# Transfers of 125 rows made as one of 112 rows and one of 13 rows, and broadcasts sent to 128 partitions

### What is the reference?

```python
# layer 1: layer norm, relational graph step, residual
H_all = jnp.einsum('rod,nd->rno', W_rel, xn) + b_rel[:, None, :]       # 16 tables of 625 x 512
msg_to_heads = H_all[rel, tails]
msg_to_tails = H_all[rel + R, heads]
agg = segment_sum(msg_to_heads, heads) + segment_sum(msg_to_tails, tails)
x = x + relu(xn @ W_self.T + b_self + agg)
# layer 2: layer norm, l2 norm, attention against 100 learned slots, two matmuls, residual
qk = einsum('bsghd,blgd->bghsl', q, kc) / sqrt(128)                    # 8 x 16 heads, 625 x 100 scores
z = einsum('bghsl,blgd->bsghd', softmax(qk), vc).reshape(b, s, 16384)
h1 = silu(l2norm(z) * g1 @ wz_w1 + wz_b1)                              # 16384 -> 1024
out = silu(l2norm(h1) * g2 @ wz_w2 + wz_b2)                            # 1024 -> 512
return x + out
```

### What does the change do?

Each transfer of 125 rows (the input, the edge lists, the table blocks, the stash of the first layer's result and its reload, the output) becomes two, of rows 0 to 111 and 112 to 124, in a row on the same queue. The broadcasts `brel`, `brow` and `b2b` are sent to all 128 partitions, of which the first 125 are read. Semaphore counts follow. Nothing of the computation changes.

```diff
+CUTS = ((0, 112), (112, RB))
-    brel = graph.put("brel", [RB, 2, D])
+    brel = graph.put("brel", [128, 2, D])
-    brow = att.put("brow", [RB, UC])
+    brow = att.put("brow", [128, UC])
-    b2b = tail.put("b2b", [RB, D])
+    b2b = tail.put("b2b", [128, D])
...
         for b in range(NB):
-            sp.dma_start(xin[:, b, :], x[b * RB:(b + 1) * RB, :]).then_inc(x_in[b], 16)
+            for lo, hi in CUTS:
+                sp.dma_start(xin[lo:hi, b, :], x[b * RB + lo:b * RB + hi, :]).then_inc(x_in[b], 16)
...
-            sp.dma_start(brel[:, k, :], b_rel[bass.ds(r, 1), :].to_broadcast([RB, D])).then_inc(brel_in[k], 16)
+            sp.dma_start(brel[:, k, :], b_rel[bass.ds(r, 1), :].to_broadcast([128, D])).then_inc(brel_in[k], 16)
...
-            sp.dma_start(ei[:, n, :], a.rearrange("(p t) -> p t", t=ET)).then_inc(S["edges_in"], 16)
+            for lo, hi in CUTS:
+                sp.dma_start(ei[lo:hi, n, :], a[lo * ET:hi * ET].rearrange("(p t) -> p t", t=ET))\
+                    .then_inc(S["edges_in"], 16)
...
-                sp.dma_start(h_table[j // R][row:row + RB, :], hout[:, j % 2, b, :])\
-                    .then_inc(h_saved[j % 2][b], 16)
+                for lo, hi in CUTS:
+                    sp.dma_start(h_table[j // R][row + lo:row + hi, :], hout[lo:hi, j % 2, b, :])\
+                        .then_inc(h_saved[j % 2][b], 16)
...
-        sp.dma_start(x1_stash.rearrange("(b p) d -> p b d", p=RB), x1[:, :, :]).then_inc(S["x1_saved"], 16)
+        stash = x1_stash.rearrange("(b p) d -> p b d", p=RB)
+        for lo, hi in CUTS:
+            sp.dma_start(stash[lo:hi, :, :], x1[lo:hi, :, :]).then_inc(S["x1_saved"], 16)
...
-            sp.dma_start(brow[:, :], bqk_rows[:, bass.ds(v * UC, UC)].to_broadcast([RB, UC]))\
+            sp.dma_start(brow[:, :], bqk_rows[:, bass.ds(v * UC, UC)].to_broadcast([128, UC]))\
...
             sp.wait_ge(S["o_ready"], b + 1)
-            sp.dma_start(out[b * RB:(b + 1) * RB, :], o[:, b, :]).then_inc(S["out_done"], 16)
-        sp.wait_ge(S["out_done"], 16 * NB)
+            for lo, hi in CUTS:
+                sp.dma_start(out[b * RB + lo:b * RB + hi, :], o[lo:hi, b, :]).then_inc(S["out_done"], 16)
+        sp.wait_ge(S["out_done"], 32 * NB)
...
-                dve.wait_ge(h_saved[k][b], 16 * (j // 2))
-            dve.tensor_tensor(hout[:, k, b, :], ps[0:RB, 5 + n % 3, :], brel[:, k, :], ALU.add)\
+                dve.wait_ge(h_saved[k][b], 32 * (j // 2))
+            dve.tensor_tensor(hout[:, k, b, :], ps[0:RB, 5 + n % 3, :], brel[0:RB, k, :], ALU.add)\
```

More of the change, by code:

```diff
@@ L422, in _ @@
         sp.wait_ge(S["h_mm"], HO * (U - 1) + HH)
-        sp.dma_start(b2b[:, :], b2.to_broadcast([RB, D])).then_inc(S["fin_in"], 16)
-        sp.wait_ge(S["x1_saved"], 16)
-        sp.dma_start(x1r[:, :, :], x1_stash.rearrange("(b p) d -> p b d", p=RB)).then_inc(S["fin_in"], 16)
+        sp.dma_start(b2b[:, :], b2.to_broadcast([128, D])).then_inc(S["fin_in"], 16)
+        sp.wait_ge(S["x1_saved"], 32)
+        for lo, hi in CUTS:
+            sp.dma_start(x1r[lo:hi, :, :], stash[lo:hi, :, :]).then_inc(S["fin_in"], 16)
         for b in range(NB):
             sp.wait_ge(S["o_ready"], b + 1)
-            sp.dma_start(out[b * RB:(b + 1) * RB, :], o[:, b, :]).then_inc(S["out_done"], 16)
-        sp.wait_ge(S["out_done"], 16 * NB)
+            for lo, hi in CUTS:
+                sp.dma_start(out[b * RB + lo:b * RB + hi, :], o[lo:hi, b, :]).then_inc(S["out_done"], 16)
+        sp.wait_ge(S["out_done"], 32 * NB)
     @block.gpsimd
@@ L456, in _ @@
                            base=-1, pattern=[[1, EP]], channel_multiplier=-1).then_inc(S["consts"], 1)
-        pool.wait_ge(S["edges_in"], 48)
+        pool.wait_ge(S["edges_in"], 96)
         for n in range(2):
@@ L501, in _ @@
                 for b in range(NB):
-                    pool.wait_ge(h_saved[k][b], 16 * (R // 2) * (d + 1))
+                    pool.wait_ge(h_saved[k][b], 32 * (R // 2) * (d + 1))
             for n in range(MD):
@@ L523, in _ @@
         pool.wait_ge(S["lm_mm"], 1)
-        pool.wait_ge(S["x1_saved"], 16)
+        pool.wait_ge(S["x1_saved"], 32)
         for a in (at_h, at_l):
@@ L678, in _ @@
             hi_p(0, kb)
-        act.wait_ge(S["x1_saved"], 16)
+        act.wait_ge(S["x1_saved"], 32)
         def unit_step(v, k):
@@ L786, in _ @@
         for b in range(NB):
-            dve.wait_ge(x_in[b], 16)
+            dve.wait_ge(x_in[b], 32)
             ins = dve.bn_stats(stat[:, b, :], xin[:, b, :])
@@ L1040, in _ @@
             lo_p(0, kb)
-        dve.wait_ge(S["x1_saved"], 16)
+        dve.wait_ge(S["x1_saved"], 32)
         def add_h(v, n):
@@ L1062, in softmax @@
                 dve.wait_ge(S["score_mm"], q + 1)
-                dve.tensor_tensor(prob[:, j % SR, :], ps[0:RB, j % 2, 0:UC], brow[:, :], ALU.add)\
+                dve.tensor_tensor(prob[:, j % SR, :], ps[0:RB, j % 2, 0:UC], brow[0:RB, :], ALU.add)\
                     .then_inc(S["biased"], 1)
@@ L1181, in _ @@
         link(dve.tensor_scalar(hrn[:, :], hrn[:, :], float(F2) ** 0.5, None, ALU.mult))
-        dve.wait_ge(S["fin_in"], 32)
+        dve.wait_ge(S["fin_in"], 48)
         for b in range(NB):
@@ L1185, in _ @@
             dve.scalar_tensor_tensor(out=o[:, b, :], in0=ps[0:RB, OB[b], :], scalar=hrn[:, b:b + 1],
-                                     in1=b2b[:, :], op0=ALU.mult, op1=ALU.add).then_inc(S["o_sh"], 1)
+                                     in1=b2b[0:RB, :], op0=ALU.mult, op1=ALU.add).then_inc(S["o_sh"], 1)
         for b in range(NB):
```

### What did one profiled run look like?

How to read it: one execution, slowest core, us unless ns; L and a number is a source line. 1 busy time by engine, 2 the same in 40 slices (tenths; PEclk the granted TensorE clock), 3 DMA queues, 4 the chain that set the end, 5 groups by cost and what they waited for, 6 DMA issues and landing times.

```text
span 2128.6 us, 34067 instructions
## 1 busy us (share of the span) xinstructions
PE 2026.0 (95%) x12526; PEld 1891.9 (89%) x12526; DVE 1302.7 (61%) x2386; ACT 714.1 (34%) x1011; POOL 980.4 (46%) x893
## 2 busy tenths in 40 slices
PE   6999998878899999999999999999999999999997
PEld 5877766337799999999999999999999999999995
DVE  5896664664566555565666555556566555556565
ACT  2113333432333333333333333333333333333342
POOL 2564555760444444445444444444444444444444
PEclk9999999658899999999999999999999999999999
DMA  4456765673111112111221112111221112111121
GB/s 146 153 186 238 254 226 163 178 236 112 59 68 68 64 63 83 63 63 63 88 77 67 63 63 83 63 63 63 80 85 67 63 63 77 68 63 63 53 82 42
DMA packets 51063, 208.65 MB, mean 98 GB/s; under 512 B 6172, under 2 KB 10300, under 8 KB 35778
## 3 DMA queue, kind: packets, MB, share of 16 engines
q1 hardware_dynamic: 37730, 164.42, 21.2%
q0 software_dynamic: 13280, 43.53, 6.8%
HBM read 184.83 MB, written 23.09 MB: 98 GB/s over the span
## 4 chain that ended last, share of the span: by engine, by line
PE 82%; DVE 5%; POOL 4%; DMA 4%; issue 2%; ACT 2%; SPq 0%; DVEq 0%; POOLq 0%; ACTq 0%
PE ps L1196 23%; PE ps L1198 23%; PE ps L1197 23%; PE ps L1400 5%; PE ps L1450 3%; DMA msg<-h_table,row_i 3%; POOL tile_val L492 2%; POOL msg L509 2%; PE ps L1269 1%; ACT wr_h L595 1%; DVE msg_l L783 1%; PE ps L1270 1%; DVE wr_l L783 1%; DMA wr_raw<-in_w_rel_t 1%; DVE ht_l L783 0%
## 5 line engine op out<-in xcount | busy, mean ns | idle before, releaser
L1196 PE MATMUL ps<-z_h,w_h 128*128 128x314 f32 x2048 | 641.2, 313 | 3.8 <-DVE acc L1049 3.8
L1198 PE MATMUL ps<-z_h,w_l 128*128 128x314 f32 x2048 | 630.0, 308 | 0.0
L1197 PE MATMUL ps<-z_l,w_h 128*128 128x314 f32 x2048 | 627.6, 306 | 0.0
L517 POOL TENSOR_TENSOR w_l<-w_raw,w_h 128x512 fp32r<-128x512 f32 x256 | 335.6, 1339 | 223.0 <-ACT w_h L595 218.9
L1196 PEld LDWEIGHTS ps<-z_h,w_h 128*128 128x128 f32 x2048 | 386.4, 189 | 5.9 <-DVE acc L1049 4.0
L1197 PEld LDWEIGHTS ps<-z_l,w_h 128*128 128x128 f32 x2048 | 387.3, 189 | 0.2
L1198 PEld LDWEIGHTS ps<-z_h,w_l 128*128 128x128 f32 x2048 | 385.8, 188 | 0.0
L548 POOL TENSOR_TENSOR prob<-prob,srec 125x400 f32<-125x400 f32 x160 | 136.7, 855 | 503.1 <-DVE srec L1072 503.1
L1049 DVE TENSOR_TENSOR acc<-acc,ps 128x314 f32<-128x314 f32 x512 | 239.2, 477 | 111.9 <-PE ps L1198 111.8
L684 ACT ACTIVATE prob<-prob 125x400 f32<-125x400 f32 x160 | 86.0, 538 | 526.6 <-DVE prob L1068 526.6
L574 POOL TENSOR_TENSOR zacc<-zacc,zsq 128x628 f32<-128x628 f32 x128 | 197.6, 1544 | 140.2 <-ACT zsq L709 140.2
(11 more groups left out here) (223 smaller groups left out, 3458.8 us busy)
## 6 DMA issues: line engine op xcount, KB each, us to landing
w_raw<-in_wz_w SPq DMA_DIRECT2D x64, 1024.0 KB, 4.8
wq_raw<-in_wq_t SPq DMA_DIRECT2D x32, 1024.0 KB, 6.7
h_table<-hout SPq DMA_DIRECT2D x80, 250.0 KB
wr_raw<-in_w_rel_t SPq DMA_DIRECT2D x17, 1024.0 KB, 10.2
brow<-bqk_rows SPq DMA_DIRECT2D x32, 195.3 KB
wkv<-in_w_kv SPq DMA_DIRECT2D x4, 1024.0 KB, 7.8
brel<-in_b_rel SPq DMA_DIRECT2D x16, 250.0 KB
msg<-h_table,row_i POOLq DMA_INDIRECT x166, 4.6
```

The costliest lines, as they stand in the source:

```text
L517: pool.tensor_tensor(w1_l[f][:, h, :], w1_raw[:, h, :], w1_h[f][:, h, :].bitcast(F32), ALU.subtract).then_inc(S["w1_lo"], 1)
L1196: pe.matmul(dst, lh, rh, start=start, stop=False)
L1197: pe.matmul(dst, lh, rl, start=False, stop=False)
L1198: return pe.matmul(dst, ll, rh, start=False, stop=stop)
```

### How fast was the old version?

| | us |
|---|---|
| time, median of 3 (2125.46 to 2140.97) | 2125.76 |
| profiled execution, its own time | 2130.34 |
| span of the profile | 2128.6 |
| PE busy | 2026.0 (95%) |
| DVE busy | 1302.7 (61%) |
| POOL busy | 980.4 (46%) |
| ACT busy | 714.1 (34%) |

### What was expected?

TensorE was taken to bound the kernel nearly everywhere; start 6, first gather 1.5, less crowding and bias row 2, and end 6 sum to 15.5 us saved, so 2110 us, range 2099 to 2119.

### Did it help?

New time over old: 0.9946, so faster.

| | before | after |
|---|---|---|
| time, median (lowest to highest) | 2129.82 us, 20 runs (2125.46 to 2140.97) | 2118.85 us, 20 runs (2114.51 to 2124.98) |
| ratio, 95% interval | 1 | 0.9946 (0.9937 to 0.9955) |
| span of the profiled execution | 2128.6 us | 2118.0 us |
| PE / DVE / ACT / POOL busy | 2026.0 / 1302.7 / 714.1 / 980.4 us | 2025.4 / 1302.5 / 713.8 / 977.8 us |

The kernel is faster by 0.54% (0.45% to 0.63%), that is by 11.5 us of 2129.8 (9.6 to 13.4), reckoned from the ratio; the two medians lie 11.0 us apart. No engine has less to do; it is waiting that went. The loop runs as it did: from the first row transfer `brow` to the last it takes 520.0 to 1982.1 us before and 515.3 to 1977.1 after, 1462.1 and 1461.8.

The account below looks back on a forecast made before the run.

Parts of the forecast that it names:

- within 1%: Whole kernel: time changes by no more than 1% either way, chance 0.72; faster by over 1% had 0.25, slower 0.03.
- the start: Before the first matmul: weights land by about 11 us instead of 17.35, TensorE starts 6 us earlier, and this carries through.
- TensorE bounds the kernel nearly everywhere: Main loop 100.00 of 100 us busy, table stage 59.75 of 60; a transfer's cost counts only where TensorE waits for it.
- the first gather: Last table block before the first gather: half of its 9.50 us landing goes, but TensorE has other work, so 1 to 2 us.
- The output: After the last block is ready: of 10.1 us of output draining, 6 us saved, with ten issues at 0.44 us.
- less crowding and the bias row: While tables and gathers share the DMA engines, and at the bias row ahead of the loop: perhaps 2 us more.
- The way to a slower time: Table weight loads: some 90 additional issues at 0.44 us hold them back, 10 us reaches TensorE, 2136 us; no separate chance given.

### Why was the prediction right, and which terms were off?

Forecast was a gain of 15.5 us to 2110 us, within 2099 to 2119, and "within 1%" as the likeliest. Measured: 2118.85 us, a gain of 11.5 us (9.6 to 13.4). The time is 8.9 us above the forecast and 0.15 us inside the range, so that it fell inside is partly luck. About half of the miss is the base: the kernel before has a median of 2129.8 us over twenty runs, not the 2125.8 of three from which the forecast set out. The rest is the gain, of which the start was taken too large.

**The main cause of the gain** is that a 125-row transfer uses 5 of the 16 DMA engines and one of 112 rows all 16, at the two places where nothing else can hide a transfer: at the start, where TensorE has nothing until input and first weights have landed, and after the last matmul. While 125-row transfers drained, the DMA share stood at 0.33 with 124 to 128 GB/s; with 112 and 13 rows it was 0.79 with 246 GB/s. It is shown by the same change cut at row 115 (115 = 5 x 23): twice the transfers as well, and no gain (ratio 0.9996, 0.9987 to 1.0005), with the drain at the end back at 9.9 us. For the five output blocks the trace has 25 packets under 512 B before, 75 with the cut at 115 and 145 with the cut at 112, which is 5 x 5, 5 x (5 + 10) and 5 x (16 + 13). The Trainium skill, page "DMA: Bandwidth & Descriptors", in the section on why a DMA increments its semaphore by 16, says that the hardware queue takes the largest number up to 16 that divides the slowest dimension on both sides. By that rule 125 and 115 rows get 5 engines, 112 get 16 and 13 get 13; the shares of this case agree (5/16 = 0.31 beside the 0.33 measured).

**TensorE bounds the kernel nearly everywhere, so only the start, the first gather and the end count.** Right. With only the input and the edge lists cut the kernel was 4.7 us faster (2.6 to 6.6), with only the output cut 4.3 us (1.9 to 6.8), with all the rest cut but these 2.8 us (0 to 5.5). The three ratios multiply to 0.9945; the whole change has 0.9946, closer than intervals of some 2 us each way can vouch for. In the loop nothing moved (1462.1 and 1461.8 us from its first row transfer to its last).

**The output: of 10.1 us of draining, 6 us are saved.** Right: 4.5 us are left after the last block, 5.6 saved in the trace, and the kernel with only the output cut is 4.3 us faster, with 5.6 inside its interval.

**The start: the first weights land by about 11 us, so TensorE starts 6 us earlier, and this carries through.** This is the term that was mis-sized: the weights landed at 13.35 us, and the first table matmul came 4.0 us earlier. The estimate took the engines for free behind the input; in fact they were 0.83 to 0.93 busy from 2 to 14 us, with input, constants, the first weights, edge lists, bias rows and the second weights all in flight. Putting the edge lists behind the second weights raised the rate between 11 and 14 us from 189 to 360 GB/s, and yet brought the first weights only to 12.90 us.

Of the 4.0 us, 3.1 are left when the first table block is stored. The chain of waits of the kernel after shows where the rest went:

```profile
23.46 0.43 PE ps L1207
23.89 0.38 PE ps L1205
24.27 0.23 PE ps L1206
24.50 0.23 PE ps L1207
```

A matmul of 512 columns takes 0.43 us up to 24.3 us and 0.23 from there on; before, it was 0.43 from 22.44 to 26.2. So the slow stretch lasted 5.8 us instead of 3.8. The granted clock is 0.50 of full speed between 18 and 24 us, the lower of its two levels (1.2 of 2.4 GHz); the record of the kernel before says 1.00 there in spite of the same 0.43 us, so the pace of the matmuls is the surer reading.

It is tempting to blame the earlier start, since TensorE now stood idle for 4.1 us ahead of this stretch (14.35 to 18.44) where it had stood 1.1. The other traces do not bear that out. With the output alone cut, with all but start and output, and with the cut at 115 it stood idle for 1.7, 1.0 and 1.0 us, and had no slow stretch at all; with the table stores alone 1.1 us of idle time were followed by 3.3 slow ones, with the start alone cut 4.7 by 3.3. The slow stretch varies from execution to execution, and these runs do not show that the change lengthens it. With the start alone cut the whole lead of 3.2 us at the first matmul was still there at the first stored block, so "this carries through" is not refuted.

**The first gather 1 to 2 us, less crowding and the bias row perhaps 2 more.** In size right, as far as it can be told: 2.8 us with an interval from 0 to 5.5 for all but start and output, and 1.5 us for the table stores alone, which the noise does not tell from none (0.9 slower to 3.6 faster). The first gather's wait for a table block, 12.9 us on GpSimd, no longer shows; GpSimd waits 9.6 us for VectorE instead, and that gather is issued at 168.8 us instead of 175.3, while TensorE has other work. The two traces show another 1.7 us of lead (2.6 to 4.3) won during the last gathers, where no store is in flight: 14 of 67 issues on GpSimd lasted over 1.1 us instead of 22. With the table stores alone cut it was 19, with only the start cut 38, and there 4.6 us were lost. That is variation between executions as far as these runs show, not a gain of the change; what makes an issue long was not found.

**The way to a slower time: doubled issues hold back the weight loads, 2136 us.** Did not come. With the table stores alone cut, which is eighty more issues of 0.3 to 0.4 us, the kernel was not slower (1.5 us faster, within 0.9 slower to 3.6 faster); and at the start issues that had been held up became short (see the last part).

### What carries over to other kernels?

Look at the DMA share where a single kind of transfer is in flight: a share that stands still near k/16 points to a row count with the wrong divisors, and cutting off the remainder (112 + 13 for 125) gives the rest of the engines back, while a cut into two pieces that keeps the divisor (115 + 10) gives nothing. It pays where the transfer is exposed, here the first input and the last output, each 4 to 5 us of 2130; for all other transfers together these runs cannot tell the gain from none. When several megabytes are queued at the start, count the landing of the one that matters from all bytes in flight at the measured rate. And before a difference of 1 or 2 us between two traces is put down to a change, look whether the same stretch differs as much between kernels that are alike in it: the slow matmuls at the start (0 to 5.8 us of them) and the last gathers (87.8 to 94.9 us) both did.

### What did the runs show of the hardware that was not expected?

An issue on the queue can be held up by transfers of 125 or 115 rows that are still ahead of it. The first bias row was issued in 5.22 us before and in 0.42 us after; with it the second weights were issued at 14.38 and at 10.30 us. First the kernel before, then the one after:

```profile
9.12 5.22 SPq L327 DMA_DIRECT2D brel<-in_b_rel  x1
...
14.38 0.35 SPq L323 DMA_DIRECT2D wr_raw<-in_w_rel_t  x1
```

```profile
9.83 0.42 SPq L329 DMA_DIRECT2D brel<-in_b_rel  x1
10.30 0.43 SPq L325 DMA_DIRECT2D wr_raw<-in_w_rel_t  x1
```

It is what lies ahead, not the broadcast's own form: with the input and the edge lists cut and the broadcast left at 125 partitions it was issued in 0.29 us, with them uncut and the broadcast sent to 128 in 5.38 us. In the four kernels with 125-row input this issue ends at 14.3 to 14.7 us, 0.03 to 0.08 us before VectorE begins on the last block of x.

A like delay shows in the stash of the first layer's result, 1250 KB in two transfers: with the cut at row 115 one of the two issues took 14.2 us, with the cut at 112 it took 2.5 us (ns, least, median, most):

```profile
L383 SPq DMA_DIRECT2D x_stash<-x x2: 293/7260/14227, 477.4 to 477.8; - x2
```

```profile
L383 SPq DMA_DIRECT2D x_stash<-x x2: 342/1404/2466, 468.6 to 469.0; - x2
```

Nor was it expected that the pace of gathers would vary so much between executions: GpSimd leaves 0.30 us between two issues in every kernel, but an issue takes 0.95 us or 1.2 to 1.4, and how many are long (13 to 38 of the last 67) moves that stretch by 7 us, more than any one part of the change.
